# A post-norm decoder layer on eight cores: four-row interleaved stacks, edge rows on SyncE's queue, shifts turned on TensorE, a new order

## Chip, cores and metric

The program runs on all 8 NeuronCores of one Trainium2 chip. Each core takes 4 of the 32 batch entries (x is 256 tokens by 256 channels per entry), and the cores exchange nothing. The metric is the device time in microseconds of the slowest core; the kernel before took 171.16 us (median of 3 runs, 169.99 to 171.25).

## What is computed

Per batch entry the reference does three residual blocks, each followed by a layer norm without weights:

```python
# 1: causal self-attention, 16 heads of 16, scores through rank-32 projections
q_lr = einsum('bhtd,hdr->bhtr', q, Wq_lsr); k_lr = einsum('bhtd,hdr->bhtr', k, Wk_lsr)
scores = einsum('bhir,bhjr->bhij', q_lr, k_lr) / sqrt(32); causal mask; softmax; @ v; @ Wo.T + bo
# 2: cross-attention with 120 context rows, 8 heads' scale, mask after the softmax
# 3: r = sigmoid(xr @ W_r.T); k = square(relu(xk @ W_k.T)); out = r * (k @ W_v.T)
#    where xr, xk mix each token with the token before it
x = layernorm(x + block(x))          # after each of the three
```

## The kernel before, in words

Every engine runs a written order of stages, one string per engine (`SP_ORDER`, `PE_ORDER`, `ACT_ORDER`, `DVE_ORDER`, `POOL_ORDER`). A word such as `S1.3` is stage S of batch entry 1, part 3; an engine does its words strictly in that order and waits on semaphores inside each.

Precision comes from splitting: a float32 operand is cut into a rounded "high" part and a "low" remainder, and a product is the sum of three products. The head's stages `lsr0`, `bias0`, `fold0` (PE, L405 to L435) fold the rank-32 projections into Wq, `folded0` and `weight0.*` (DVE, L886 to L901) split the weights, and `xhi`/`xlo` split x (ScalarE L680, GpSimd L816). Then `q`, `k` and `v` (L480, L489) fill a PSUM bank each. ScalarE's `qhi`/`khi` (L688) and VectorE's `qlo`/`klo` (L935) turn a bank into the high and low halves of `parts`.

SyncE's `spread` (L341) copies `parts` from SBUF into `stack`. In `stack` the 16 channels of a head stand on the partition axis three times (high, high, low for the queries; high, low, high for the keys), on every third row of 48, with three edge rows and two shift rows behind them: 53 rows in each half of the 128 partitions. The edge rows carry the causal mask of 64-token blocks, so that one matmul gives masked scores. GpSimd's stage `rows` (L1109) loads them from DRAM once for each of the three ring buffers of `stack`.

Stage `S` (L523, with the inner causal triangle added at L536) computes scores with queries on the partition axis. VectorE's `max` (L957) takes row maxima; `neg` (L969 to L976) negates them, splits them into high and low and turns them with a 32x32 block transpose. SyncE's `maxima` (L350) writes the turned maxima to DRAM and `shift` (L359) reads them back into the two shift rows of `stack`. Stage `T` then computes the scores again, transposed and already shifted by the maxima; ScalarE's `exp` (L725) makes probabilities, and `PV` (L570) multiplies them with v. S and T fill two wide PSUM tiles by turns: each must wait until the user two before it has been read by `max` or `exp`.

The rest of an entry is `out`, `yhi`, `ylo`, `z`, `res` (first residual and its statistics, L1003 to L1012), `dev` (the power -0.5 on GpSimd, L1140), `norm` (VectorE, L1043), `xt`, `sc`, `smax`, `aexp`, `g`, `zz`, `ress`, `norm` part 1, `xx`, the token mixing `mixk` and `mixr`, `kf`, `relu`, `sq`, `ksq` (VectorE, L1077), `klow`, `rf`, `vf`, `gate`, `sum`, `stat`, `norm` part 2 and `store`. These products go by turns through two one-bank PSUM tiles `ps_m`. The words `warm` (L666) are matmuls on zeros; before the change 20 of them, of 4 matmuls each, stand in the last part of `PE_ORDER`.

## Time and profile before

| | |
|---|---|
| runs | 169.99, 171.16, 171.25 us |
| the profiled execution | 171.4 us, its slowest core (7) with a span of 169.2 us |
| spans of the 8 cores | 164.2 to 169.2 us; granted clock 0.941 (core 7) to 0.972 |
| busy in the span of core 7 | PE 139.9 us, PE weight loads 112.2, VectorE 119.7, ScalarE 64.5, GpSimd 40.4 |
| DMA | 14.0 MB, SyncE's queue 29.5% of 16 engines' span, GpSimd's queue 1.8% |
| spreads | 48 transfers of 128 KB |
| shift path | 8 writes of 16 KB to DRAM, 16 reads of 8 KB |
| chain that ended last | PE 35%, issue 22%, VectorE 16%, DMA 10%, GpSimd 9% |

The span is the time from the first to the last instruction of one core; the device time of the same execution is 2.2 us longer. "Busy" adds up instruction durations; matmuls overlap, so PE's share says how seldom it stood idle and not how near it is to its peak. The granted clock is a share of TensorE's 2.4 GHz.

### The profile page before, as it was taken

To read this page: it belongs to the slowest core of one execution; us is meant where nothing else is said; L and a number is where in the kernel's file an instruction comes from. 1 tells how busy PE (TensorE), PEld (TensorE's weight loads), DVE (VectorE), ACT (ScalarE), POOL (GpSimd) and SP (SyncE) were. 2 spreads that over 40 slices of the span, in tenths; PEclk is the share of its full clock that TensorE was granted. 3 is DMA by queue.
4 is the path that set the end of the run, shared out by engine and by line. 5 is a ranking of instruction groups with operands and counts; after the bars stand their busy time and mean duration, and the time that the engine had idled before them with its cause. 6 is when DMAs were issued, how large, how long until landed. Compare 5 with 4: busy or idle time off the path is not lost.

```text
span 169.2 us, 3564 instructions; the slowest of 8 cores (164.2 to 169.2 us)
## 1 busy us (share of the span) xinstructions
PE 139.9 (83%) x1300; PEld 112.2 (66%) x1300; DVE 119.7 (71%) x279; ACT 64.5 (38%) x121; POOL 40.4 (24%) x51
## 2 busy tenths in 40 slices
PE   0469299999299999999799999999978967889930
PEld 0459288678268675886567878697847956767830
DVE  3143921789347596777789978879998877788752
ACT  3101330201262560527524577754756116602500
POOL 0083323000110400301051215340181712511001
PEclk9999858999956995999999999999999999999996
DMA  4893467667967401064600030000100100110101
GB/s 79 210 269 88 143 187 187 99 167 201 248 155 205 90 10 31 10 188 122 166 12 0 4 99 1 8 4 14 52 2 20 46 2 0 33 35 0 62 0 62
DMA packets 12970, 14.00 MB, mean 83 GB/s; under 512 B 3770, under 2 KB 9786, under 8 KB 12923
## 3 DMA queue, kind: packets, MB, share of 16 engines
q1 hardware_dynamic: 12761, 13.28, 29.5%
q0 software_dynamic: 192, 0.49, 1.8%
q8 instruction: 10, 0.16, 0.5%
q14 instruction: 7, 0.06, 0.1%
HBM read 6.30 MB, written 1.18 MB: 44 GB/s over the span
## 4 chain that ended last, share of the span: by engine, by line
PE 35%; issue 22%; DVE 16%; DMA 10%; POOL 9%; ACT 4%; SPq 2%; POOLq 1%; DVEq 0%; ACTq 0%
PE ps_m L480 8%; PE ps_m L489 6%; PE ps_wide L523 5%; DVE row_max L957 5%; DMA stack<-shift_dram 4%; PE ps_o L570 2%; DMA yu<-in_lsr 2%; DMA stack<-parts 2%; POOL rstd L1140 2%; PE ps_wide L536 2%; PE ps_m L441 2%; PE ps_m L603 2%; DMA shift_dram<-shift_turned 2%; ACT p L725 2%; POOL yT_lo L822 2%
## 5 line engine op out<-in xcount | busy, mean ns | idle before, releaser
L957 DVE TENSOR_REDUCE row_max<-ps_wide 128x4 f32<-128x1024 f32 (+1 forms) x24 | 28.7, 1211 | 4.6 <-PE ps_wide L536 4.4
L523 PE MATMUL ps_wide<-stack 53*128 53x256 f32 (+3 forms) x256 | 27.6, 315 | 4.8 <-DMA stack<-shift_dram 3.1
L725 ACT ACTIVATE p<-ps_wide 128x1024 f32<-128x1024 f32 x24 | 24.3, 1026 | 15.6 <-PE ps_wide L536 15.5
L523 PEld LDWEIGHTS ps_wide<-stack 53*128 53x128 f32 (+1 forms) x256 | 18.6, 191 | 12.5 <-issue 7.0
L1140 POOL TENSOR_TENSOR rstd<-var,neg_half 128x2 f32<-128x2 f32 x12 | 9.2, 765 | 38.2 <-DVE var L1012 38.0
L816 POOL TENSOR_TENSOR xT_lo<-x_in,xT_hi 128x512 fp32r<-128x512 f32 x4 | 5.3, 1314 | 35.2 <-ACT xT_hi L680 35.2
L570 PE MATMUL ps_o<-p,v_pad 128*32 128x256 f32 (+1 forms) x256 | 13.2, 352 | 0.0
L666 PE MATMUL ps_m<-idle 128*128 128x256 bf16 x80 | 10.3, 273 | 2.3 <-DVE sum L1019 1.1
L822 POOL TENSOR_TENSOR yT_lo<-y32T,yT_hi 128x512 fp32r<-128x512 f32 x4 | 5.2, 1301 | 25.0 <-ACT yT_hi L731 25.0
L935 DVE SCALAR_TENSOR_TENSOR parts<-ps_m,bq_fold,parts 128x256 fp32r<-128x256 f32 x8 | 3.5, 473 | 10.5 <-ACT parts L688 10.5
L570 PEld LDWEIGHTS ps_o<-p,v_pad 128*32 128x32 f32 x256 | 7.8, 117 | 4.1 <-issue 0.9
L666 PEld LDWEIGHTS ps_m<-idle 128*128 128x128 bf16 x80 | 7.2, 98 | 4.3 <-DVE sum L1019 1.3
L480 PE MATMUL ps_m<-xT_hi,hi_Wq 128*128 128x256 f32 x16 | 6.1, 379 | 4.7 <-POOL xT_lo L816 3.1
L1003 DVE BATCH_NORM_STATS2 bn<-sum 128x6 f32<-128x256 f32 x24 | 9.0, 417 | 0.3
L828 POOL TENSOR_TENSOR x_res<-x_res,c 128x512 f32<-128x512 f32 x4 | 5.1, 1278 | 16.0 <-DMA x_res<-in_x 16.0
L688 ACT ACTIVATE parts<-ps_m,cols 128x256 fp32r<-128x256 f32 x8 | 3.4, 471 | 14.4 <-DMA stack<-parts 8.4
L688 ACT ACTIVATE parts<-ps_m,bq_fold 128x256 fp32r<-128x256 f32 x8 | 3.4, 471 | 13.1 <-PE ps_m L480 13.1
L1043 DVE TENSOR_SCALAR sum<-sum,mv,rstd 128x256 f32<-128x256 f32 x16 | 5.9, 408 | 3.0 <-POOL rstd L1140 3.0
L935 DVE SCALAR_TENSOR_TENSOR parts<-ps_m,cols,parts 128x256 fp32r<-128x256 f32 x8 | 3.5, 478 | 5.8 <-ACT parts L688 5.8
L480 PEld LDWEIGHTS ps_m<-xT_hi,hi_Wq 128*128 128x128 f32 x16 | 4.1, 254 | 5.4 <-issue 3.3
L775 ACT COPY x2T<-ps_m 128x512 f32<-128x512 f32 x4 | 2.3, 587 | 13.6 <-PE ps_m L468 13.6
L986 DVE STREAM_TRANSPOSE yu<-ps_o 128x512 f32<-128x512 f32 x8 | 5.7, 708 | 1.4 <-PE ps_o L570 1.4
(152 smaller groups left out, 369.6 us busy)
## 6 DMA issues: line engine op xcount, KB each, us to landing
stack<-parts SPq DMA_DIRECT2D x48, 128.0 KB, 3.0
x_in<-in_x_turned SPq DMA_DIRECT2D x4, 256.0 KB, 6.7
...
out_x<-sum SPq DMA_DIRECT2D x8, 128.0 KB, 1.8
...
```

Source lines behind the costliest of these rows:

```text
L480: last = nc.tensor.matmul(bank[:, a * T:(a + 1) * T], ww, ss, start=(e == 0), stop=(e == len(terms) - 1))
L489: last = nc.tensor.matmul(bank[:, j * C:(j + 1) * C], ss, ww, start=(e == 0), stop=(e == len(terms) - 1))
L523: nc.tensor.matmul(target[:, at_h:at_h + width], stack[slot_of(n)][r0:r0 + rows_n, left, h // 2, rows_at:rows_at + P], stack[slot_of(n)][r ...
L570: last = nc.tensor.matmul(ps_o[VW * j:VW * (j + 1), half, at_g + T - width:at_g + T], v_pad[slot_of(n)][:, tile, h, :], p[:, c, at_h:at_h ...
L666: nc.tensor.matmul(bank[:, 0:2 * P], idle[:, 0:P], idle[:], start=True, stop=True)
L688: last = nc.scalar.activation(parts[s][:, 0, a, :], bank[:, a * T:(a + 1) * T], ACT.Identity, bias=bias[a])
L725: nc.scalar.activation(p[:, c, :], wide_of("T", n, c)[:], ACT.Exp).then_inc(exp_done[c], 1)
L822: ops.tensor_tensor(yT[1][:], y32T[:], yT[0][:].bitcast(F32), ALU.subtract).then_inc(g_["yT_lo"], 1)
L935: last = nc.vector.scalar_tensor_tensor(parts[s][:, 1, a, :], bank[:, a * T:(a + 1) * T], bias[a], parts[s][:, 0, a, :].bitcast(F32), op0= ...
L957: nc.vector.tensor_reduce(row_max[:, half, :, j0:j0 + nj, tile], wide_of("S", n, c)[:].rearrange("p (g j w) -> p g j w", j=nj, g=2), AX_X, ...
L1003: last = nc.vector.bn_stats(bn[i][:, j, :], src[:, j, :])
L1140: nc.gpsimd.tensor_tensor(rstd[i][:], var[i][:], neg_half[:], ALU.pow).then_inc(rstd_done[i], 1)
```

## The change

- **Stack.** The channels stand on every fourth row of 64 per half (`KINDS = 4`): rows 0, 1, 2 of each four are the three copies, every fourth row is free for edge, ones and shift rows. All scores use 64 rows. A transfer now takes both halves, so a batch entry is spread by 6 transfers of 256 KB instead of 12 of 128 KB, issued in four words (high query, high key, low query, low key).
- **Edge rows.** `edges` loads five small rows; ScalarE's `edgesr` rounds and widens them into the last stack; GpSimd's `blank` fills each stack with zeros; SyncE's `rows` copies the edge rows from SBUF. For entry 3, which uses stack 0 again, `clear` zeroes the shift rows first.
- **Shifts.** `turn` transposes the maxima on TensorE into a `ps_m` bank, `turnc` copies them out on VectorE, and `shift` copies from SBUF straight into the stack. The DRAM tensor is gone.
- **Head.** q and k of entry 0 use other PSUM tiles (`ps_o`, `ps_wide`) and are split in halves; the loads have a new order; `warm` words of 8 and of 4 matmuls stand before and between the head's products.
- **Norms and squares.** `norm` parts 0 and 1 run on ScalarE (16 instructions, with a bias of minus mean times rstd that GpSimd makes in two small instructions), `ksq` runs on ScalarE; the last norm (`fin`) stays on VectorE.
- All five orders are new.

```diff
+KINDS = 4
+STACK_ROWS = KINDS * DH
+EDGE_ROW = STACK_ROWS - 4 * KINDS - 1
+ONES_ROW = EDGE_ROW + 3 * KINDS
+SPREAD = 3
 SP_ORDER = """
...
+    square0 lsr0 wq0 x0 wk0 x1 cols0 wx0 small0 edges0 wvo0 spread0 spread0.2 x2 spread0.1 rows0 spread0.3 res0 ctx1
+    wf0 spread1.1 spread1.3 spread1 spread1.2 rows1 rows2 shift0 x3 ctx0 whole0 shift0.1 spread2 spread2.2 spread2.1
...
 PE_ORDER = """
...
+    warm20.8 warm21.8 lsr0 fold0 warm22.8 q0 bias0 k0 wx0 warm4.4 q1 c0 k1 S0.2 S0 v0 S0.3 S0.4 v1 turn0 S0.5 S0.1 q2
+    k2 S1.3 S1 v2 turn0.1 T0 S1.2 pb0 S1.1 T0.2 kx0 T0.5 S1.5 k3 T0.3 T0.1 turn1 PV0 T0.4 S1.4 q3 S2 PV0.1 S2.2 S2.1
...
 ACT_ORDER = """
...
+    xhi0 xhi1 qhi0 qhi0.1 khi0 khi0.1 edgesr0 qhi1 khi1 xhi2 vpad0 vpad1 qhi2 khi2 vpad2 xhi3 exp0 exp0.2 kxc0 exp0.5
...
 DVE_ORDER = """
...
+    still0 zero0 lsrc0 folded0 weight0.1 biasc0 qlo0 klo0 qlo0.1 klo0.1 bvrep0 wxc0 weight0.2 weight0.3 qlo1 cc0
+    max0.2 max0 klo1 max0.3 neg0 max0.4 weight0.4 turnc0 max0.1 max0.5 neg0.1 qlo2 max1.3 klo2 max1 turnc0.1 max1.2
...
 POOL_ORDER = """
...
+    consts0 blank0 xlo0 blank2 xlo1 blank1 xlo2 xlo3 resc0 ylo0 dev0 xp0 ylo1 resc1 dev0.1 dev1 xrlo0 xp1 resc2 ylo2
...
+            def spread(n, part):
+                s, low = part % 2, part // 2
...
+                for w in (((0, 1), (0, 2)), ((2,), (1,)))[low][s]:
+                    sp.dma_start(stack[slot_of(n)][w::KINDS, s].bitcast(F32).rearrange("d j t -> d (j t)"),
+                                 parts[s][:, low].bitcast(F32).rearrange("p a t -> p (a t)")) \
+                        .then_inc(stack_loaded[s][slot_of(n)], 16)
...
+            def edge_rows(n, part):
+                sp.wait_ge(blanked[n], 1)
+                sp.wait_ge(edges_rounded, 2)
+                for g in range(2):
+                    r0 = 64 * g + EDGE_ROW
+                    sp.dma_start(stack[n][r0:64 * g + STACK_ROWS:KINDS].bitcast(F32).rearrange("p s j t -> p (s j t)"),
+                                 edges_at.bitcast(F32).rearrange("p s j t -> p (s j t)")).then_inc(rows_loaded[n], 16)
...
+            def load_shift(n, half):
                 sp.wait_ge(v_["shift_turned"], 2 * n + half + 1)
...
+                    sp.dma_start(stack[slot_of(n)][r0:64 * g + STACK_ROWS:KINDS, 0, 4 * half:4 * half + 4].bitcast(F32)
+                                 .rearrange("p j t -> p (j t)"),
+                                 shift_turned[16 * g:16 * g + 16, half, :]).then_inc(shift_loaded[slot_of(n)][half], 16)
...
+            def turn(n, half):
+                bank = bank_free("turn", n, half)
+                pe.wait_ge(v_["shift_lo"], 2 * n + half + 1)
+                nc.tensor.transpose(bank[0:BLOCK, 0:P], shift_parts[:, half].rearrange("p g w j i -> p (g w j i)").bitcast(F32), ident) \
+                    .then_inc(filled["f_turn"], 1)
...
+            def edgesr(n, part):
+                act.wait_ge(loaded["loaded_edges"], 16)
+                act.wait_ge(blanked[RING - 1], 1)
+                for s in range(2):
+                    nc.scalar.copy(edges_at[:, s], edge_raw[:, s:s + 1].to_broadcast([EDGE_ROWS, PAIRS, T])) \
+                        .then_inc(edges_rounded, 1)
...
+            def ksq(n, part):
+                act.wait_ge(a_["k_relu_done"], n + 1)
+                wait(act, v_["k_act_lo"], n)
+                nc.scalar.activation(flat(k_act_f32), flat(k_relu), ACT.Square).then_inc(v_["k_squared"], 1)
...
+            def turnc(n, half):
+                dve.wait_ge(filled["f_turn"], 2 * n + half + 1)
                 if n:
+                    dve.wait_ge(shift_loaded[slot_of(n - 1)][half], dma_count(n - 1, 2))
+                nc.vector.tensor_copy(shift_turned[:, half, :], bank_of("turn", n, half)[0:BLOCK, 0:P]) \
                     .then_inc(v_["shift_turned"], 1)
...
+            def blank(n, part):
+                nc.gpsimd.memset(stack[n][:].bitcast(F32).rearrange("p s j t -> p (s j t)"), 0.0).then_inc(blanked[n], 1)
...
                 nc.gpsimd.tensor_tensor(rstd[i][:], var[i][:], neg_half[:], ALU.pow).then_inc(rstd_done[i], 1)
+                if shifted(n, i):
+                    nc.gpsimd.tensor_scalar(neg_mean[i][:], mv[i][:, :, 0], -1.0, None, ALU.mult) \
+                        .then_inc(neg_mean_done[i], 1)
+                    pool.wait_ge(rstd_done[i], n + 1)
+                    pool.wait_ge(neg_mean_done[i], shifted_before(n, i) + 1)
+                    nc.gpsimd.tensor_tensor(neg_mr[i][:], neg_mean[i][:], rstd[i][:], ALU.mult).then_inc(neg_mr_done[i], 1)
```

## Rows read from the trace of the kernel before

**Rows 1.** Busy time by stage: PE, PEld, DVE, ACT, POOL, granted clock, DMA share, GB/s

```profile
0.00:29.20 29.20, 18.07 (x86) 16.48 (x86) 11.47 (x27) 5.43 (x10) 9.57 (x21) 0.88 0.63 166
29.20:45.90 16.70, 13.21 (x123) 10.13 (x123) 12.25 (x20) 2.89 (x8) 0.00 (x0) 1.00 0.74 178
45.90:120.00 74.10, 72.31 (x796) 54.68 (x798) 58.24 (x136) 39.07 (x67) 17.35 (x17) 0.93 0.27 68
120.00:152.00 32.00, 26.35 (x219) 22.39 (x220) 27.38 (x70) 13.49 (x32) 12.08 (x11) 1.00 0.05 18
```

**Rows 2.** Chain of waits, 5 to 14 us: start, duration, what

```profile
1.75 3.97 DMA yu<-in_lsr
...
7.65 0.98 PE ps_m L432 x4
...
11.31 0.69 DVE lo_Wq L892
...
12.12 2.08 PE ps_m L480 x8
```

**Rows 3.** Timeline of the head, in order of start

```profile
8.12 1.26 POOL L816 TENSOR_TENSOR xT_lo<-x_in,xT_hi 128x512 fp32r<-128x512 f32 x1 [7.67 <-ACT xT_hi L680]
...
10.96 0.31 POOL L1123 MEMSET mask_s<- 128x256 bf16 x1
...
14.37 0.29 POOL L1132 CAST identb<-square 128x128 bf16<-128x128 f32 x1
...
18.87 1.63 DVE L892 SCALAR_TENSOR_TENSOR lo_Wo<-p,hi_Wo 128x512 fp32r<-128x512 f32 x1
...
22.79 3.62 PE L441 MATMUL ps_m<-p 128*128 128x256 f32 x8
...
29.18 0.51 PE L523 MATMUL ps_wide<-stack 51*128 51x256 f32 x4
...
30.71 0.70 PE L454 MATMUL ps_m<-hi_Wo,yu 128*128 128x256 f32 x2 [0.24 <-ACT v_pad L709]
...
32.64 0.69 PE L456 MATMUL ps_m<-sum,ones_row 1*128 1x256 f32 x2
```

**Rows 4.** Chain of waits, 28 to 48 us

```profile
36.30 3.00 DMA shift_dram<-shift_turned
...
39.62 6.15 DMA stack<-shift_dram
...
45.91 0.66 PE ps_wide L523 x8
```

**Rows 5.** Stack transfers: issue min/median/max in ns; then KB and us to landing

```profile
L341 SPq DMA_DIRECT2D stack<-parts x48: 547/583/1212, 17.0 to 80.5; - x48
...
stack<-parts SPq DMA_DIRECT2D x48, 128.0 KB, 3.0
```

**Rows 6.** Busy time of the stretch behind the first T, columns as Rows 1

```profile
45.90:53.00 7.10, 6.95 (x43) 5.60 (x44) 4.29 (x8) 3.54 (x7) 1.27 (x1) 0.56 0.69 168
```

**Rows 7.** Groups of instructions by line and form: busy us, mean ns, idle before

```profile
L725 ACT ACTIVATE p<-ps_wide 128x1024 f32<-128x1024 f32 x24 | 24.3, 1026 | 15.6 <-PE ps_wide L536 15.5
L957 DVE TENSOR_REDUCE row_max<-ps_wide 128x4 f32<-128x1024 f32 x16 | 19.1, 1212 | 2.2 <-PE ps_wide L536 2.0
...
L1043 DVE TENSOR_SCALAR sum<-sum,mv,rstd 128x256 f32<-128x256 f32 x16 | 5.9, 408 | 3.0 <-POOL rstd L1140 3.0
...
L935 DVE SCALAR_TENSOR_TENSOR parts<-ps_m,cols,parts 128x256 fp32r<-128x256 f32 x8 | 3.5, 478 | 5.8 <-ACT parts L688 5.8
...
L688 ACT ACTIVATE parts<-ps_m,bq_fold 128x256 fp32r<-128x256 f32 x8 | 3.4, 471 | 13.1 <-PE ps_m L480 13.1
```

**Rows 8.** Timeline of entry 3's last stages

```profile
150.28 0.69 POOL L1140 TENSOR_TENSOR rstd<-var,neg_half 128x2 f32<-128x2 f32 x1 [3.98 <-DVE var L1012]
...
159.35 0.64 ACT L796 ACTIVATE k_act_hi<-k_relu 128x512 fp32r<-128x512 f32 x1
...
159.35 0.69 DVE L1077 TENSOR_TENSOR k_act_f<-k_relu 128x512 f32<-128x512 f32 x1 [1.11 <-ACT k_relu L791]
```

More of the change, by code:

```diff
@@ L199, in decoder_layer @@
         rstd = [sb(f"rstd{i}", [P, NT]) for i in range(3)]
+        neg_mr = [sb(f"neg_mr{i}", [P, NT]) for i in range(3)]
+        neg_mean = [sb(f"neg_mean{i}", [P, NT]) for i in range(3)]
         x1T = sb("x1T", [P, KC, T])
@@ L240, in decoder_layer, with shifted, shifted_before @@
         x1_ready, x2_ready = sem("x1_ready"), sem("x2_ready")
+        ON_ACT = [(stage, n, part) for stage, n, part in steps_of(ACT_ORDER) if stage in ("norm", "fin")]
+        def shifted(n, i):
+            return any(m == n and (part == i if stage == "norm" else i == 2) for stage, m, part in ON_ACT)
+        def shifted_before(n, i):
+            return sum(shifted(m, i) for m in range(n))
         x3_ready = [sem(f"x3_ready{j}") for j in range(NT)]
@@ L380, in _ @@
                       "x": lambda n, part: load_x(n), "spread": spread,
-                      "maxima": save_shift, "shift": load_shift, "res": lambda n, part: load_res(n),
+                      "edges": lambda n, part: load_edges(), "shift": load_shift, "rows": edge_rows, "clear": clear_shift, "res": lambda n, part: load_res(n),
                       "ctx": lambda n, part: load_ctx(n), "store": store}
@@ L497, in q @@
                 pe.wait_ge(g_["xT_lo"], n + 1)
-                rows_out_split(bank, "Wq", xT[slot_of(n)]).then_inc(filled["f_q"], 1)
+                for a in range(KC):
+                    half_out_split(half_of("q", n, a), "Wq", xT[slot_of(n)], a).then_inc(filled["f_q"], 1)
             def k(n, part):
-                bank = bank_free("k", n)
+                if n:
+                    bank_free("k", n)
                 if n == 0:
@@ L504, in k @@
                 pe.wait_ge(g_["xT_lo"], n + 1)
-                rows_out_split(bank, "Wk", xT[slot_of(n)]).then_inc(filled["f_k"], 1)
+                for a in range(KC):
+                    half_out_split(half_of("k", n, a), "Wk", xT[slot_of(n)], a).then_inc(filled["f_k"], 1)
             def v(n, part):
@@ L803, in tanh, with normalised, norm, fin @@
                 nc.scalar.activation(flat(r_tanh), bank_of("rf", n)[:], ACT.Tanh, scale=0.5).then_inc(a_["r_tanh_done"], 1)
-            stages = {"xhi": xhi, "qhi": qhi, "khi": khi, "vpad": vpad, "exp": exp, "yhi": yhi, "xtc": xtc,
+            def normalised(n, i, tiles):
+                src, dst, ready = ((sum1, x1, (x1_ready,) * NT), (sum2, x2, (x2_ready,) * NT), (sum3, x3, x3_ready))[i]
+                act.wait_ge(neg_mr_done[i], shifted_before(n, i) + 1)
+                if i == 1:
+                    wait(act, g_["sum3_done"], n)
+                    wait(act, filled["f_xx"], n)
+                for j in tiles:
+                    last = nc.scalar.activation(dst[:, j, :], src[:, j, :], ACT.Identity, bias=neg_mr[i][:, j:j + 1],
+                                                scale=rstd[i][:, j:j + 1])
+                last.then_inc(ready[tiles[-1]], 1)
+            def norm(n, i):
+                normalised(n, i, (0, 1))
+            def fin(n, j):
+                normalised(n, 2, (j,))
+            def ksq(n, part):
+                act.wait_ge(a_["k_relu_done"], n + 1)
+                wait(act, v_["k_act_lo"], n)
+                nc.scalar.activation(flat(k_act_f32), flat(k_relu), ACT.Square).then_inc(v_["k_squared"], 1)
+            stages = {"edgesr": edgesr, "norm": norm, "fin": fin, "ksq": ksq, "xhi": xhi, "qhi": qhi, "khi": khi, "vpad": vpad, "exp": exp, "yhi": yhi, "xtc": xtc,
                       "kxc": kxc, "vxc": vxc, "aexp": aexp, "anrm": anrm, "gc": gc, "xxc": xxc, "xkhi": xkhi, "xrhi": xrhi, "relu": relu,
@@ L1041, in norm, with fin @@
                     wait(dve, filled["f_xx"], n)
-                for j in range(NT):
+                for j in tiles:
                     last = nc.vector.tensor_scalar(dst[:, j, :], src[:, j, :], mv[i][:, j, 0:1], rstd[i][:, j:j + 1],
                                                    ALU.subtract, ALU.mult)
-                    if i == 2 or j == NT - 1:
-                        last.then_inc(ready[j], 1)
+                last.then_inc(ready[tiles[-1]], 1)
+            def norm(n, i):
+                normalised(n, i, (0, 1))
+            def fin(n, j):
+                normalised(n, 2, (j,))
             def smax(n, part):
@@ L1136, in dev @@
                 pool.wait_ge(var_done[i], n + 1)
[L1137 removed]
+                for ready in (x1_ready, x2_ready, *x3_ready)[i:i + (2 if i == 2 else 1)]:
+                    wait(pool, ready, n)
                 if n == 0:
```

245 lines of the change are left out of this document (122 added, 123 removed).

## The prediction

> **What bounds the kernel now.** I read the busy time by stage first [rows 1]. Four stretches show. Up to 29.2 us (the first S matmul [rows 3]) nothing of the attention has begun, and PE is busy 18.1 of 29.2 us. From there to 45.9 us (the first T [rows 4]) PE is busy 13.2 of 16.7. From 45.9 to 120 us PE is busy 72.3 of 74.1: here TensorE's order sets the pace. From 120 to 152 us VectorE (27.4 of 32) and the chain of entry 3 share it, and behind that entry 3's chain stands alone.
>
> The chain of waits says what ends each of the first two. In the head it is the load of the low-rank factors, then matmuls and splits up to q0 at 12.12 [rows 2]. Behind the first scores it is the way of the shifts: 3.00 us to DRAM, a wait for the queue, 6.15 us back, and T at 45.91 [rows 4]. PE's clock is the third thing: from 45.9 to 53.0 the granted clock is 0.56, nearly all of it at the lower level of 1.2 GHz, after the wait for the shifts [rows 6].
>
> So time taken out ahead of 45.9 us should be kept, as the work behind it is a full PE queue that moves forward as a whole.
>
> **The profiled execution** took 171.4 us with a span of 169.2; the median is 171.16, so the sum made against it holds for the median within 0.3 us.
>
> **Term 1, the first S (29.18 before).**
> - q0. The low-rank load is issued second instead of third, 0.5 us earlier, and the bias matmuls (0.98 us [rows 2]) leave the place ahead of `fold`: q0 could start at 12.12 - 0.5 - 1.0 = 10.6. GpSimd must also be there. Its constants ran from some 0.4 us before 10.96 to 14.66, 4.1 us [rows 3], and start now at 0.5, so end at 4.6. A blank is 128x4096 elements; the nearest row is a memset of 128x256 in 0.31 us [rows 3]. Between a start cost of a third of that and none, it is 3.4 to 5.0 us; I take 3.4, and 5.0 for the range. Then x's remainder, 1.26: done at 9.3 (10.9). q0 at 10.6.
> - Halves. q0's 12 matmuls take 1.4 us at full clock and 2.6 at half (eight took 2.08 [rows 2]). Bias and its copy 0.6 to 1.1, then four ScalarE halves of 0.47 [rows 7]: 14.6 to 16.2. I take 14.9, as the 20 warm matmuls fill the gaps.
> - `edgesr` writes 2 x 2048 elements a row; the 1024-element exp takes 1.03 [rows 7], so 2 x 1.9. Done at 18.7. `rows0` waits for it on SyncE, and the last query/key transfer (`spread0.3`) stands behind `rows0`: 2 + 1 issues of 0.58 and 3.0 to landing [rows 5] give 23.4.
> - The other branch: wx0 (3.62 at half clock, rows 3; about half at full), q1, VectorE's splits, the bias row c0 (30.71 to 33.33, 2.6 us [rows 3]), k1. It comes to 23.2.
> - So S at 23.4 instead of 29.2, **-5.8**. Its upper end is 28: half clock +1.5, slow blanks +1.0, and a 256 KB transfer that lands in 6.0, twice the row, +2.
>
> Contention is in this stretch too. VectorE's lo_Wo took 1.63 us beside a running GpSimd instruction, lo_Wq 0.69 without one [rows 3, 2]. The blanks run beside VectorE's splits; if they cost each of three splits that 0.94 us, S comes up to 2.8 later, +1 of it on the path. I take nothing, since the slow row stands beside a two-input GpSimd operation and a memset reads nothing.
> The Trainium skill (GPSIMD Engine Reference, Key points) says that GpSimd shares its SBUF interfaces with VectorE, with contention for VectorE instructions with two SBUF inputs; by that rule the blanks would cost the splits of Wk, Wv and Wo, and the sum would end about 2 us later.
>
> **Term 2, S to T (16.7 us before).** Now VectorE's order is the chain: seven maxima at 1.17 to 1.21 (8.3), klo1, qlo2, klo2 at 0.88 (2.6), one weight split (1.1), two `neg` (0.8), one `turnc` (0.3): 13.1 [rows 7], plus 0.7 ahead and 0.3 for a TensorE turn behind, 14.1. The turn waits for klo2's bank, so it is this chain and not the shift that holds T. The shift itself: SyncE is free of `spread1` and `rows2` at 32.0, one hop instead of two, landing in 2.7 to 6.15 us [rows 4, 5]: 34.7 to 38.2, beside 37.5. T at **37.5** instead of 45.9, so term 2 gives -2.6. The 24 fewer spread issues (14 us of SyncE at 0.58) lie inside this; if a 256 KB issue costs twice a 128 KB one, 1.2, SyncE's time is what it was and T moves 2 us.
>
> **Term 3, behind T.** v2 now stands ahead of it, -1.4. The slow spell: 7.1 us at 0.56 lose 3.1 against full clock [rows 6], 1.1 of them v2's own; -2.0. Seven turns more on PE, at 0.1 to 0.3 each [rows 2, 4]: +1.2. The edge and clear transfers lie on an idle queue. Wider contraction (64 rows for 51 or 53) moves no more columns: nothing.
>
> **Term 4, the end.** VectorE loses eight norms (0.82 a pair [rows 7]) and four squares (0.69 [rows 8]), 9.3 us. Up to 120 us that is cover, as PE is full. Behind 120 there are three norms and three squares, 4.5 us; with VectorE 86% busy I credit 2.6. Against it, on entry 3's chain: two small GpSimd instructions behind each rstd (0.69 [rows 8]), bounds 0.1 and 0.69 each, taken at 0.25, twice: +1.0; and `ksq` now follows `sq` on ScalarE, +0.6. Net -1.0.
>
> **Sum.** -5.8 - 2.6 - 1.4 - 2.0 + 1.2 - 1.0 = -11.6. My walk has each hand-over at its best; some 25 on the new path at 0.02 to 0.14 us, and new turn-taking waits on `ps_m`, take back an estimated 1.6. **-10.0, 161.4 us.**
>
> **Rivals.**
> - *The head is only half won* (0.18). A slow blank, contention, a 256 KB transfer that lands late, or a shift that queues behind 768 KB of weights and takes its 6.15 us [rows 4], put T at 41 to 43, 3 to 5 us earlier than before. For it: all of SyncE's stages stand in one order. 165 to 168 us.
> - *No change* (0.06). T comes early, but the loads of weights and contexts, or PE's clock, give it back: one more spell as in rows 6 costs 3, and missing fillers as much. 169.5 to 172.9.
> - *Slower* (0.09). ScalarE becomes the bound in 45.9 to 120. A norm stands in ScalarE's strict order behind GpSimd's power; whatever exp is behind it waits, the wide tile is not freed, and PE stops. ScalarE gets 9 us more work on 39 of 74 [rows 1]. If each of eight norms holds it for stats, power and two small steps, 2.7 us, that is 21 us, less the 10 won: 177 to 182. It decides from 1.3 us a norm on. Against it: exps have 15.6 us of idle time before them [rows 7], so there is slack of 0.65 an exp.
>
> **The numbers.** The forecast (0.67) has its own range, 158 to 165. Range for 8 in 10: 157 to 167.5, into the first rival. A change under 1% can't be told from none here. Faster by over 1%: 0.67 + 0.18 = 0.85. Same: 0.06. Slower: 0.09.
>
> **What would show it.** First S near 23.4, first T near 37.5, with VectorE and not a DMA as releaser; blanks of 3.4 us; a 256 KB spread issue near 0.6 us; PE over 95% busy from T to the last T; no clock near 0.5 in the 7 us behind the first T; norm to norm 0.5 us longer on entry 3; ScalarE's exps never a long releaser of PE. A first T behind 41, or PE idle behind a ScalarE norm, proves me wrong.

## The result, and the profile after

The changed kernel takes **175.86 us** (median of 4 runs, 175.62 to 176.06); the kernel before took 170.57 us beside it. The ratio is **1.031, 95% interval 1.025 to 1.037**: slower. The forecast was 161.4 us, 157 to 167.5, with 0.85 on faster. It was wrong.

A kernel has a second, slower state, in which the cores of one die have a lower granted clock, so every time below is the median of the executions outside it (one for e5 and e14, two for e3, e7, e8, e10, e13 and e17), while the profiled executions of e5, e8, e14, e16 and e17 are in it.

Where the time went is seen by three marks on TensorE. I take the start of the first mask matmul of an S tile (half a microsecond behind the first S matmul), of the first mask matmul of a T tile, and of the last one, as the timeline of each core has them, and the median over the 8 cores of a profiled execution. "Half clock" is the time of the profile's clock record at 1.2 GHz, from 40 to 150 us, median of the cores. The last column is the device time.

| kernel | first S | first T | last T | span | half clock | device time |
|---|---|---|---|---|---|---|
| before | 29.0 | 44.1 | 117.1 | 166.0 | 5.1 | 170.57 |
| changed | 29.7 | 49.3 | 122.3 | 171.7 | 13.7 | 175.86 |
| e5 small rows early | 31.0 | 47.2 | 116.8 | 165.9 | 6.8 | 167.91 |
| e10 spread first | 21.1 | 44.2 | 112.8 | 161.9 | 0 | 167.41 |
| e15 e10 with idle matmuls | 21.8 | 44.0 | 112.7 | 161.8 | 0 | **165.92** |
| e17 e15 with the blanks | 25.7 | 46.4 | 115.6 | 164.9 | 0 | 168.30 |

So the span is 5.7 us longer: +0.7 at the first S, +4.5 from there to the first T, +0.5 behind it. The head won nothing, the second stretch lost, and nothing of what terms 3 and 4 were to bring shows.

**The head.** Timeline of the changed kernel, slowest core (3): start, duration, engine, line, operation, out<-in, [idle before, and what ended it].

```profile
9.29 3.52 POOL L1213 MEMSET stack<- 128x4096 f32 x1
9.88 3.22 DVE L989 TENSOR_SCALAR hi_Wk<-p 128x512 fp32r<-128x512 f32 x1
13.13 1.63 DVE L992 SCALAR_TENSOR_TENSOR lo_Wk<-p,hi_Wk 128x512 fp32r<-128x512 f32 x1
15.79 2.16 SPq L380 DMA_DIRECT2D stack<-parts  x3
16.97 3.69 ACT L750 CAST stack<-sum 5x2048 fp32r<-5x2048 f32 x2
20.73 1.62 SPq L399 DMA_DIRECT2D stack<-stack  x2
22.45 1.40 SPq L380 DMA_DIRECT2D stack<-parts  x1
28.75 0.50 PE L586 MATMUL ps_wide<-stack 64*128 64x256 f32 x4 [3.34 <-DMA stack<-parts]
```

The first S, 29.18 in [rows 3], is at 28.75. The blank runs from 9.29 to 12.81, and VectorE's first part of the split of Wk, which starts beside it, ends at 13.10: 3.22 us (2.80 to 4.63 on the eight cores) for an operation that takes 0.42 where nothing runs beside it. The second part stands beside GpSimd's next operation, which ends at 14.21, and takes 1.63. The first parts of the spread are issued at 15.79. The fourth part waits in SyncE's order for `rows0`, and that for the copy of the edge rows on ScalarE (ends 20.66). Its issue starts at 22.45, and it lands 6.21 us behind that by the chain of waits (6.2 to 6.8 on the eight cores):

```profile
22.45 6.21 DMA stack<-parts
```

**S to T.** The same core, 35 to 49 us.

```profile
35.30 6.72 SPq L399 DMA_DIRECT2D stack<-stack  x4
37.88 0.27 DVE L1076 COPY shift_turned<-ps_m 32x128 f32<-32x128 f32 x1
42.07 5.05 SPq L407 DMA_DIRECT2D stack<-shift_turned  x2
43.68 0.67 PE L586 MATMUL ps_wide<-stack 64*128 64x256 f32 x4 [2.78 <-DMA stack<-stack]
49.01 1.11 PE L586 MATMUL ps_wide<-stack 64*128 64x128 f32 x8
```

Four small copies of edge rows (slots 1 and 2) keep SyncE from 35.30 to 42.02. S1.3 waits for the rows of slot 1, until 43.68; the shift, turned and copied by 38.15, is issued behind them, at 42.07, and its two issues hold the queue for 5.05. The first T, 45.91 in [rows 4], is at 49.01, behind S1 and v2. On this core TensorE reached it late enough not to wait; on the other seven it waited for the shift besides, 0.56 to 1.53 us. Core 4 has the longest of these waits, 9 us behind its turned shift (copied by 39.85):

```profile
48.87 0.67 PE L586 MATMUL ps_wide<-stack 64*128 64x128 f32 x8 [1.53 <-DMA stack<-shift_turned]
```

The two hops over DRAM took about as long: 36.30 to 45.91 [rows 4].

**Behind the first T.** Busy time by stage, columns as in [rows 1].

```profile
0.00:29.20 29.20, 20.50 (x118) 16.25 (x118) 14.76 (x29) 9.21 (x13) 16.16 (x19) 1.00 0.59 159
29.20:50.00 20.80, 17.99 (x144) 15.08 (x142) 13.88 (x22) 4.53 (x13) 1.27 (x1) 0.77 0.53 153
50.00:125.00 75.00, 73.87 (x782) 54.81 (x780) 53.23 (x122) 41.87 (x70) 18.12 (x24) 0.88 0.20 66
...
47.00:68.00 21.00, 21.00 (x149) 14.97 (x148) 8.98 (x15) 7.28 (x11) 2.48 (x2) 0.51 0.37 121
68.00:125.00 57.00, 55.87 (x653) 42.38 (x649) 45.32 (x110) 35.24 (x61) 15.63 (x22) 1.00 0.16 50
```

PE is 98% busy from T to the last T, as forecast, but for 21 us of that it is at half clock: 149 matmuls, 7 a us, against 11 a us behind 68. TensorE had been idle 2.8 us ahead of 43.68. Half clock lies ahead of T too: 0.77 from 29.2 to 50 here, where the kernel before has 1.00 from there to its first T [rows 1]. The median core has 6.8 us of it between first S and first T, which is 3.4 us of work and so most of the 4.5 lost there.

From the page, the blanks and the norms on ScalarE (line, engine, operation, count | busy, mean ns | idle before), and the spread's transfers (KB, us to landing):

```profile
L1213 POOL MEMSET stack<- 128x4096 f32 x3 | 10.5, 3514 | 0.0
L889 ACT ACTIVATE x<-sum,neg_mr,rstd 128x256 f32<-128x256 f32 x8 | 4.4, 596 | 9.2 <-POOL neg_mr L1250 5.5
stack<-parts SPq DMA_DIRECT2D x24, 256.0 KB, 3.3
```

### The profile page after: what moved, and what is told of

Same layout as the page of the kernel before. It is cut to its first block, busy times and chain, and to the rows that moved or that the text cites. A ratio compares the mean times of both kernels' runs of the same rounds, so it can differ in the third digit from the quotient of the medians.

```text
span 174.3 us, 3746 instructions; the slowest of 8 cores (170.3 to 174.3 us)
## 1 busy us (share of the span) xinstructions
PE 153.3 (88%) x1372; PEld 121.0 (69%) x1372; DVE 114.9 (66%) x259; ACT 78.8 (45%) x143; POOL 49.9 (29%) x64
## 4 chain that ended last, share of the span: by engine, by line
issue 38%; PE 31%; DVE 10%; POOL 8%; ACT 6%; DMA 4%; SPq 1%; POOLq 1%; DVEq 0%; ACTq 0%
PE ps_m L549 8%; PE ps_wide L586 4%; PE ps_m L735 4%; DMA stack<-parts 4%; PE ps_o L639 3%; POOL x_res L928 2%; ACT stack L750 2%; PE ps_m L682 2%; DVE hi_Wk L989 2%; POOL yT_lo L922 2%; POOL rstd L1244 2%; PE ps_wide L599 2%; PE ps_m L691 1%; PE ps_m L700 1%; DVE sum L1120 1%
## 5 line engine op out<-in xcount | busy, mean ns | idle before, releaser
L586 PE MATMUL ps_wide<-stack 64*128 64x256 f32 (+1 forms) x256 | 30.6, 344 | 6.5 <-DMA stack<-parts 3.3
L586 PEld LDWEIGHTS ps_wide<-stack 64*128 64x128 f32 x256 | 21.1, 216 | 14.6 <-issue 10.7
L735 PE MATMUL ps_m<-idle 128*128 128x256 bf16 x144 | 20.3, 296 | 1.3 <-DVE idle L976 1.0
L735 PEld LDWEIGHTS ps_m<-idle 128*128 128x128 bf16 x144 | 14.5, 106 | 4.9 <-DVE idle L976 1.0
L1213 POOL MEMSET stack<- 128x4096 f32 x3 | 10.5, 3514 | 0.0
L889 ACT ACTIVATE x<-sum,neg_mr,rstd 128x256 f32<-128x256 f32 x8 | 4.4, 596 | 9.2 <-POOL neg_mr L1250 5.5
L947 POOL TENSOR_TENSOR xr_lo<-dx,xr_hi 128x512 fp32r<-128x512 f32 x3 | 3.8, 1279 | 15.3 <-ACT xr_hi L862 15.3
L599 PE MATMUL ps_wide<-mask_t,identb 64*64 64x128 bf16 (+1 forms) x96 | 6.9, 277 | 0.0
L599 PE MATMUL ps_wide<-mask_s,identb 64*64 64x128 bf16 (+1 forms) x96 | 6.9, 277 | 0.0
L549 PE MATMUL ps_m<-hi_Wv,xT_hi 128*128 128x256 f32 x16 | 6.1, 382 | 0.0
```

The lines of the kernel that those rows point to most:

```text
L549: last = nc.tensor.matmul(bank[:, j * C:(j + 1) * C], ss, ww, start=(e == 0), stop=(e == len(terms) - 1))
L586: nc.tensor.matmul(target[:, at_h:at_h + width], stack[slot_of(n)][r0:r0 + STACK_ROWS, left, h // 2, rows_at:rows_at + P], stack[slot_of(n ...
L599: last = nc.tensor.matmul(o, identb[r, 64 * half:64 * half + 64], mask[r, 0:n, :], start=False, stop=True, skip_group_check=True)
L735: nc.tensor.matmul(bank[:, 0:2 * P], idle[:, 0:P], idle[:], start=True, stop=True)
L1213: nc.gpsimd.memset(stack[n][:].bitcast(F32).rearrange("p s j t -> p (s j t)"), 0.0).then_inc(blanked[n], 1)
```

## The experiments

Each group had its own runs of the kernel before: 170.03 us in the first, 168.50 in the second, 170.28 in the third, then 168.59 (e13, e14), 170.84 (e15, e16) and 170.78 (e17, e18).

### Three single steps of the changed kernel

**e2_rowsearly**: the copies for slots 0 and 1 ahead of the weights, slot 2 behind the shifts.

```diff
-  ... x2 spread0.1 rows0 spread0.3 res0 ctx1 wf0 spread1.1 ... spread1.2 rows1 rows2 shift0 x3 ctx0 whole0 shift0.1
+  ... x2 spread0.1 spread0.3 rows0 rows1 res0 ctx1 wf0 spread1.1 ... spread1.2 shift0 x3 ctx0 whole0 shift0.1 rows2
```

> The changed kernel with SyncE's order alone altered: spread0.3 goes ahead of rows0, rows1 comes directly behind rows0 (ahead of the weights wf0 and of spread1), rows2 goes behind shift0.1. The copies keep their 16 KB pieces. Theory A (rows1 and rows2 stand between spread1 and shift0): first T 3 to 6 us earlier, time 170 to 173. If instead the copies' slow pieces on the shared engines are the cost wherever they stand, T gains at most 2 us and the time stays at 174 to 176. Theory C: no change.

178.28 us (178.05 to 179.47), ratio 1.051 [1.043, 1.058]. A miss: first S 30.0, first T 49.3. The copies only moved ahead of the second spread.

**e3_blank**: GpSimd's order `consts0 blank0 xlo0 xlo1 blank2 blank1` for `consts0 blank0 xlo0 blank2 xlo1 blank1 xlo2`.

> The changed kernel with GpSimd's order altered: xlo1 goes ahead of blank2 and blank1, so no 3.5 us memset runs beside VectorE's split of Wk at 9.9 to 14.8. Theory: the memset made hi_Wk take 3.15 us and lo_Wk 1.64 where 0.5 and 0.77 stood before; both come back to under 0.8, and k0 starts near 12 instead of 14.8. Then if the head's length counts, the time falls by 1 to 3 us; if edgesr and the edge copies set the first S anyway, the first S stays at 28.7 and the time within 1 us of 175.9.

180.31 us (180.08 and 180.53), ratio 1.061 [1.057, 1.065]. A miss in the time, and a find in the trace (core 4): the split of Wk is short, and another VectorE operation now stands beside the blanks.

```profile
8.88 0.76 DVE L989 TENSOR_SCALAR hi_Wk<-p 128x512 fp32r<-128x512 f32 x1
11.54 6.97 POOL L1213 MEMSET stack<- 128x4096 f32 x2
13.83 0.47 DVE L1035 SCALAR_TENSOR_TENSOR parts<-ps_wide,cols,parts 128x256 fp32r<-128x256 f32 x1
...
14.29 4.37 DVE L1014 TENSOR_SCALAR yu<-square,cols 128x128 f32<-128x128 f32 x2
```

Two small operations that take 0.47 us together in the changed kernel take 4.37, until the blanks end at 18.51. The second parts of the query/key splits, which read PSUM, went through at 0.47 beside the same blanks. On three cores (3, 5, 7) the split of Wk was hit all the same. It began beside the remainder of x, ahead of the blanks, and was held through both; core 5:

```profile
9.87 7.89 DVE L989 TENSOR_SCALAR hi_Wk<-p 128x512 fp32r<-128x512 f32 x1
10.52 6.96 POOL L1213 MEMSET stack<- 128x4096 f32 x2
```

These three cores have their first S at 34.3 to 34.6, the other five at 27.4 to 28.8, and they are the slowest of the execution (177.0 to 178.3 us): that is where the time went.

**e4_norm_dve**: the norms 0 and 1 and `ksq` back on VectorE, at places between its neighbours.

> The changed kernel with norm 0 and 1 and ksq given back to VectorE at the places that answer to those of the kernel before (and without GpSimd's two small instructions behind the power). Theory A: everything behind the first T is PE's order up to 120 us, so the time changes by less than 1.5 us either way. Theory C (norms in ScalarE's strict order hold the exps and PE): the time falls by 3 to 6 us, to 170 to 173.

183.23 us (183.09 to 184.82), ratio 1.083 [1.071, 1.094]. Both expectations missed: in this kernel and these places the norms on ScalarE are worth 7 us. Half clock behind 40 us rose from 13.7 to 20.5 us, which makes 3.4 of the 7.

### The queue, the clock, one part alone

**e5_small_rows_early**: every fourth row from a small tile, ahead of the first spread; no large blanks, no copy on ScalarE.

```diff
-  khi0 khi0.1 edgesr0 qhi1
+  khi0 khi0.1 qhi1
-  small0 edges0 wvo0 spread0 ... rows0 spread0.3 ... rows1 rows2 shift0
+  small0 edges0 rows0 wvo0 rows1 spread0 ... rows2 spread0.3 ... shift0
+    for s in range(2):
+        sp.dma_start(stack[n][KINDS - 1::KINDS, s].bitcast(F32),
+                     edge_raw[:, s:s + 1].to_broadcast([P // KINDS, PAIRS, T])).then_inc(rows_loaded[n], 16)
```

> The changed kernel without its three large blanks, without the ScalarE copy of the edge rows, and with every fourth row of the stack (zeros and edge rows) copied in 1 KB pieces from a small tile ahead of the first spread. Theory QM (the blanks hold VectorE's splits, the 16 KB pieces of the edge rows hold the queue of SyncE and with it the shifts and x3): first S mask at 24 to 26 us (median of the cores; 29.7 in the changed kernel), first T mask at 41 to 44 (49.3), VectorE's split of Wk back at 0.5 us, whole kernel 166 to 170. Rival L (it is the landing of the 256 KB transfers, 6.2 us for the last one, that sets both): first S at 28 or later, first T at 46 or later, 171 to 175.

167.91 us in one execution, beside 168.50 for the kernel before: below the changed kernel, by how much one execution does not settle. First S (31.0) and first T (47.2) are as Rival L had them. The timeline (core 0) says why the head is late:

```profile
11.56 0.84 ACT L764 ACTIVATE parts<-ps_o,bq_fold 128x256 fp32r<-128x256 f32 x2 [1.44 <-DVE bq_fold L1005]
13.11 1.60 SPq L342 DMA_DIRECT2D p<-in_weights  x1
14.80 1.85 SPq L398 DMA_DIRECT2D stack<-sum  x2
16.75 4.43 SPq L380 DMA_DIRECT2D stack<-parts  x3
24.84 2.76 SPq L380 DMA_DIRECT2D stack<-parts  x1
```

The splits are ready at 12.4, 3 us earlier than in the changed kernel, but the weights of Wv and Wo and my rows stand ahead on SyncE, and issues of 0.6 us become 0.9 to 2.8.

**e6_small_pieces**: only the pieces of the edge copies, 1 KB instead of 16 KB, out of the raw rows, twice as many transfers. (A first form of it, e1_rows16, gave no time.)

> The changed kernel with the edge rows copied in 1 KB pieces (four transfers for a slot, out of the raw edges) instead of 16 KB pieces; blanks and order as they are. Theory Q (the 16 KB pieces hold the queue): the wait for the first shifts loses 3 to 5 us, first T mask at 45 to 46 (49.3), x3 arrives as much earlier, whole kernel 171 to 173. First S at 28.5 to 29.7, since the blanks stay. Rival (pieces do not matter, only the number of transfers ahead in the queue): first T at 49 to 51, 175 to 178.

177.32 us, ratio 1.038 [1.004, 1.073]; first T at 50.8. The theory of the large pieces falls: eight small copies hold the queue 9.26 us, where four large ones held it 5.6 to 6.7.

```profile
37.37 9.26 SPq L400 DMA_DIRECT2D stack<-sum  x8
46.67 2.03 SPq L408 DMA_DIRECT2D stack<-shift_turned  x2
```

**e7_warm_fill**: `k2 warm30.16 S1.3` for `k2 S1.3`.

> The changed kernel with 16 idle matmuls on TensorE between k2 and S1.3, where it now waits for ScalarE and the queue. Theory C (the idle stretch at 41 to 51 us brings the clock down, and that costs the rest of the loss): time at 1.2 GHz behind 40 us falls from 13.7 us (median core) to under 8, first T unchanged, first to last T shorter by 2 to 3 us, whole kernel 172.5 to 174.5. Rival (the clock falls for other reasons than this gap): low time stays at 12 to 16 us and the kernel at 175 to 178.

176.55 us, ratio 1.037 [1.002, 1.072]. Half clock behind 40 us 10.2 us on the median core, first to last T 70.4 instead of 73.0, but 20.5 us of half clock on the slowest core and the first T at 51.4. Inconclusive: the median core gained, the slowest did not.

**e8_only_turns**: the kernel before with the turns on TensorE, in the rotation of its two PSUM banks.

> The kernel before with one part alone of the change: the shifts are turned on TensorE and go to the stack in one transfer, without the way over DRAM. Theory T (the way over DRAM holds the first T in the kernel before): first S as before (29.0), first T mask at 40 to 41.5 instead of 44.1 (median core), whole kernel 166.5 to 169. Rival (the T's stand behind VectorE's maxima and splits anyway, or the turns wait for banks): first T at 43 to 45, 170 to 173.

180.53 us, ratio 1.060 [1.028, 1.093]. A miss: first T at 49.3 (44.1 before). The first turn took the bank that v1 had, v1 took k2's and so stood behind klo2, and with it S1 and q2. Half clock behind 40 us is 20.9 us.

### The order, and two more parts alone

**e9_rows_by_gpsimd** and **e10_spread_first**: both have no blanks and no copy on ScalarE; the first spread stands ahead of the weights, and c0 and v0 behind S0.3. They differ in who brings the fourth rows, GpSimd's queue (e9) or SyncE's (e10).

```diff
-  small0 edges0 rows0 wvo0 rows1 spread0 spread0.2 x2 spread0.1 rows2 spread0.3 res0 ctx1 wf0 spread1.1
+  small0 rows0 spread0 spread0.2 spread0.1 spread0.3 wvo0 x2 res0 ctx1 wf0 rows1 spread1.1
-  q1 c0 k1 S0.2 S0 v0 S0.3 S0.4
+  q1 k1 S0.2 S0 S0.3 c0 v0 S0.4
-  wxc0 weight0.2 weight0.3 qlo1 cc0 max0.2 max0 klo1 max0.3
+  wxc0 qlo1 klo1 max0.2 max0 weight0.2 weight0.3 cc0 max0.3
```

> The changed kernel without blanks and without the copy of the edge rows; every fourth row of the stack (zeros and edges) comes over GpSimd's own queue again, one transfer a slot, and SyncE's order has the four parts of the first spread ahead of the weights of Wv and Wo (c0 and v0 behind the first S's on TensorE, their weight splits behind two maxima on VectorE). Theory H (the head was lost to what stands ahead of the first spread on SyncE's queue and to the blanks, and behind it TensorE's queue moves forward as a whole): first S mask at 19 to 22 us (median core; 29.7 in the changed kernel, 31.0 with the small rows), first T at 39 to 43, whole kernel 162 to 167. Rival R (the 256 KB transfers and TensorE's own slow clock take it back): first S at 25 or later or first T at 45 or later, 168 to 173.

> The kernel with small rows early (e5) with one thing more: on SyncE's queue the rows of slot 0 and the four parts of the first spread stand ahead of the weights of Wv and Wo and of the rows of slots 1 and 2 (c0, v0 and their splits later, as in the run beside it). Theory H: first S at 21 to 24 us instead of 31.0, first T at 41 to 44, 164 to 168. Rival R: first S at 27 or later, 169 to 173. Against the run beside it this one has 1.5 MB more on SyncE's queue: 1 to 3 us later at the first S if bytes on that queue count, the same if they do not.

e9: 169.00 us, ratio 0.992 [0.988, 0.997]; first S 22.2, first T 45.8. e10: 167.41 (166.20 and 168.62) beside 170.28; first S 21.1, first T 44.2. The head came as theory H had it, 8.6 us earlier than in the changed kernel; the first T did not follow. Most of what is missing is one wait, by the waits of TensorE in e10, core 0 (engine, tile, line <- what it waited for: us, times, longest):

```profile
PE ps_m L501 <- DVE lo_Wo L990: 3.1, 1, 3.1
```

The stretch around it, same core, columns as before:

```profile
20.00:32.00 12.00, 6.77 (x36) 4.86 (x36) 6.04 (x8) 1.46 (x3) 1.26 (x1) 0.57 1.02 305
32.00:44.00 12.00, 12.00 (x111) 10.13 (x111) 9.94 (x18) 2.97 (x8) 0.00 (x0) 1.00 0.56 144
```

c0 waits for the split of Wo, whose load now stands behind the spread, and from 20 to 32 us TensorE does 36 matmuls at a clock of 0.57 while the transfers run at 305 GB/s.

**e11_only_norms**: the kernel before with norms 0 and 1 and `ksq` on ScalarE alone.

> The kernel before with one part alone: the norms of entries after the first and second residual and one square move from VectorE to ScalarE, with the two small GpSimd steps each. Theory N (VectorE is the fuller engine and its queue holds the entry behind the last T, as the run with the norms put back, 7 us slower than the changed kernel, says): 2 to 5 us faster, 165 to 168. Rival (term 4 of the prediction: what it saves ends up as 1 us): 168.5 to 170.5. Third: a ScalarE norm holds the exps, 173 or more.

173.18 us (173.07 to 173.58), ratio 1.016 [1.008, 1.024]: slower. First T as before, last T 4.6 us later. Waits of TensorE from 44 to 124 us (core 4; L824 is the norm):

```profile
PE ps_m L480 <- ACT sum L824: 2.1, 2, 1.4
PE ps_wide L535 <- ACT p L737: 0.9, 3, 0.5
```

and the busy time of that stretch; the clock is 0.91 where the same core had 0.98 in the kernel before (half clock behind 40 us 11.9 us on the median core, 5.1 before):

```profile
44.00:124.00 80.00, 75.28 (x809) 56.64 (x810) 59.44 (x132) 44.70 (x79) 19.67 (x27) 0.91 0.25 71
```

**e12_turns_own_bank**: the turns alone again, the first entry's in a PSUM tile that is idle then, so v1 keeps its place.

> The kernel before with the turns on TensorE alone as in e8, but the first entry's turns go into a PSUM bank that is idle then, so that v1 and q2 keep their banks and their places. Theory B (e8 lost because the turns took banks in the rotation and v1, S1.3 had to wait, not because of the transfer): first T mask at 42.5 to 44 us (44.1 in the kernel before, 49.3 in e8), whole kernel 168 to 171. Rival (turning on TensorE or the short transfer is itself slow): first T at 47 to 50, 175 to 181 as e8.

176.07 us, ratio 1.035 [1.026, 1.044]. First T at 43.5, as theory B says, 5.8 earlier than in e8, and without a wait for the shift; but 80 us from first to last T instead of 73. Half clock behind 40 us is 11.9 us instead of 5.1, which makes 3.4 of the 7. TensorE now waits for what VectorE does ahead of a turn (core 4):

```profile
PE ps_wide L518 <- DVE row_max L952: 2.7, 4, 1.0
PE ps_m L457 <- DVE shift_parts L965: 1.1, 1, 1.1
PE ps_m L475 <- DVE shift_turned L972: 0.3, 1, 0.3
```

### What of the head is what, and where it goes

**e13_blanks_kept**: the orders of e10 in the changed kernel, with blanks, copy and large pieces as they are. `rows0` waits for the copy on ScalarE here and so stays ahead of `spread0.3` alone.

> The changed kernel with its three blanks, its copy of the edge rows on ScalarE and its 16 KB pieces as they are, but with the orders of e10: the first spread ahead of the weights of Wv and Wo on SyncE's queue, c0 and v0 behind the first S's. It tells apart what of e10's head (first S at 21.1 us instead of 29.7) is the order of the queue and what is the blanks and the edge copy. Theory O (the order alone): first S at 21 to 23.5, kernel 168 to 171. Theory B (blanks and edge copy hold VectorE and ScalarE ahead of the last part of the spread): first S at 26 to 29, kernel 172 to 176.

176.78 us (176.19 and 177.38); first S at 30.7, later than either theory. The order alone gives nothing. The median first T is at 54.1; c0 stands behind S0.3 here too, and what else holds it was not taken apart.

**e14_t_early**: e10 with the first T ahead of k2 and S1, c0 and v1 behind S0.1, the second spread ahead of `rows1` and `wf0`.

```diff
-  q1 k1 S0.2 S0 S0.3 c0 v0 S0.4 v1 turn0 S0.5 S0.1 q2 k2 S1.3 S1 v2 turn0.1 T0 S1.2
+  q1 k1 S0.2 S0 S0.3 S0.4 turn0 S0.5 v0 S0.1 q2 turn0.1 c0 v1 T0 k2 S1.3 S1 v2 S1.2
```

> The kernel e10 (168.07 us) with the stretch from first S to first T in a new order: c0, with its wait for the split of Wo, and the other matmuls of the first entry behind S0.5, so that TensorE does not stand from 25.5 to 28.7 us; the first T ahead of k2 and S1; the weights of the last layer and the rows of slots 1 and 2 behind the second spread on SyncE's queue. Theory P (the gain of the head was given back because c0, v0 and the weights' splits stood between S and T): first T mask at 34 to 39 us instead of 44.2 (median core), whole kernel 162 to 167. Rival (the work is only moved behind the first T, where TensorE is full): first T early, but last T at 111 to 114 as in e10, and 166 to 170.

167.87 us in one execution, no better than e10. First T at 41.8, last T at 116.3 in the profiled one (171.55 us): the rival's shape. Its core 0 ran at half clock throughout its second stretch:

```profile
20.00:26.00 6.00, 3.60 (x36) 2.34 (x36) 4.57 (x7) 1.46 (x3) 1.27 (x1) 0.69 0.82 294
26.00:49.00 23.00, 21.02 (x94) 16.82 (x96) 7.70 (x15) 3.40 (x8) 0.00 (x0) 0.50 0.60 179
```

**e15_e10_warm**: e10 with idle matmuls in two gaps: `k1 warm30.8 S0.2 S0 S0.3 warm31.28 c0`.

> The kernel e10 with 8 idle matmuls on TensorE ahead of its first S and 28 behind S0.3, where it stands for 3 us until Wo is split. Theory C (TensorE's gaps at 19 to 22 and 25 to 29 us bring its clock to half, and c0, v0 and the scores behind them then run at half speed): the half-clock time between 20 and 40 us falls from 7 to 10 us to under 4, first T at 41 to 43 instead of 44.2, kernel 1 to 3 us below e10 (165 to 167). Rival (the clock falls for another reason, or idle matmuls do not hold it): half-clock time and the kernel as e10, within 1 us.

**165.92 us (165.73 to 166.20), ratio 0.972 [0.969, 0.974]** against the kernel before: it beats both kernels. Half clock from 20 to 40 us fell from 8.5 to 3.4 us on the median core, as theory C has it. The first T did not move (44.0), against that theory, and the median span is e10's, but the slowest core takes 163.9 us instead of 166.8. The row of the first gap, to be laid beside e10's:

```profile
20.00:32.00 12.00, 10.47 (x72) 7.49 (x70) 6.14 (x8) 1.46 (x3) 1.26 (x1) 0.72 1.00 303
```

**e16_c0_late**: e15 with c0 behind S1.3, its split behind the last maximum, v2 behind the first T, 16 idle matmuls in the second gap instead of 28, the second spread ahead of `rows1` and `wf0`.

> The kernel e15 with c0 behind S1.3 and its weight split behind the last maximum of the first entry, v2 behind the first T, and the second spread ahead of the rows of slot 1 and of the last layer's weights on SyncE's queue. Theory P (S to T is held by c0 and by the transfers that stand ahead of the second spread): first T mask at 36 to 40 us, kernel 162 to 166. Rival (full clock lost again, or VectorE's eleven maxima and splits are the chain anyway): first T at 41 or later, 166 to 170.

169.08 us (167.94 to 169.66), 0.986 [0.980, 0.992]: first T 42.0, last T 116.7. 3 us above e15.

**e17_blanks_alone**: e15 with the three large blanks and GpSimd's order of the changed kernel.

> The kernel e15 with one thing put back: GpSimd writes the whole of the three stack slots with zeros, in the order of the changed kernel (the rows are written a second time by the small pieces; the copy of the edge rows on ScalarE stays away). Theory M (a GpSimd blank of 3.5 us holds the VectorE instruction that runs between SBUF and SBUF beside it until it ends): VectorE's first part of the split of Wk takes 3 us instead of 0.65, the first spread starts 2 to 3 us later, first S at 23.5 to 25 instead of 21.8, kernel 167 to 170. Rival (the blanks cost nothing, the copy of the edge rows and the 16 KB pieces were all of it): first S within 0.7 us of e15, kernel 165 to 166.5.

168.30 us (168.27 and 168.32), 0.985 [0.980, 0.991]; first S at 25.7 instead of 21.8. Theory M, with the first S above its upper end. The one core where the split of Wk began early enough not to be held (core 1: 8.21, 0.42 us) has its first S at 23.7, the earliest of the eight. Core 0 shows the hold and what follows it; in e15 the same core has 0.42 us for the split, k0 at about 11.5 and q1 at 15.47.

```profile
9.12 3.98 DVE L988 TENSOR_SCALAR hi_Wk<-p 128x512 fp32r<-128x512 f32 x1 [0.38 <-DMA p<-in_weights]
9.29 3.53 POOL L1212 MEMSET stack<- 128x4096 f32 x1
14.82 0.58 PE L534 MATMUL ps_wide<-xT_hi,hi_Wk 128*128 128x256 f32 x1 [3.30 <-DVE lo_Wk L991]
21.91 0.39 PE L534 MATMUL ps_m<-xT_hi,hi_Wq 128*128 128x256 f32 x1 [0.35 <-DVE wx_fold L1018]
```

**e18_v2_behind_t**: e15 with `S1 turn0.1 T0 v2 S1.2` for `S1 v2 turn0.1 T0 S1.2`.

> The kernel e15 with v2 behind the first T instead of ahead of it, nothing else. Term 3 of the prediction took 1.4 us for v2 only as a shift of work between two stretches: then the first T comes 1.4 us earlier (42.6 instead of 44.0), the last T at the same time, and the kernel stays within 0.7 us of e15 (165.8). Rival (TensorE stands behind the first T for exps, and v2 fills that gap): kernel 1 to 2 us faster, 164 to 165. Third (v2's late end holds PV or the banks): slower by 1 us or more.

169.94 us, 0.993 [0.986, 0.999]: the third case, 4 us above e15, though the first T came 1.8 us earlier (42.2). The spans and granted clocks of its cores fall into two groups:

```profile
core 1: 166.4 us, clock 0.956
core 2: 160.3 us, clock 0.989
...
core 5: 168.3 us, clock 0.927
core 6: 161.7 us, clock 0.990
```

Cores that keep their clock take 160 to 162 us, as in e15, so on them v2 did only move, as expected; four others (1, 3, 4, 5) have half clock behind 46 us, 6.8 to 13.7 us of it. The device time is that of the slowest core, so one order that lets some cores fall costs the whole of it. e16 and e14 have the same shape, first T early and T to last T 4 to 6 us longer. Why v2's two places differ in this was not found.

## Why the prediction was wrong

**Term 1 (first S at 23.4, -5.8): the step that failed.** Measured +0.7. Three of its sizes were off.
- "If they cost each of three splits that 0.94 us ... I take nothing, since ... a memset reads nothing." The blanks have the size forecast (3.51 for 3.4), but a VectorE operation between SBUF and SBUF that stands beside one does not slow down, it is held until GpSimd's instruction ends: 3.22 instead of 0.42 us in the changed kernel, 4.37 instead of 0.47 and up to 7.89 in e3, 3.98 in e17. Put back alone, the blanks cost 3.9 us at the first S and 2.4 in the time (e17, 168.30, against e15, 165.92, each beside its own runs of the kernel before). The bound came from two rows of the kernel before that I misread. Beside them stood

```profile
11.33 0.31 POOL L1124 MEMSET mask_t<- 128x256 bf16 x1
...
18.49 1.45 POOL L816 TENSOR_TENSOR xT_lo<-x_in,xT_hi 128x512 fp32r<-128x512 f32 x1 [3.84 <-ACT xT_hi L680]
```

lo_Wo's 1.63 us [rows 3] end at 20.50, 0.56 behind the end of that second GpSimd instruction (19.94): it was a hold already, and not a price of 0.94 a split. And lo_Wq's 0.69 us [rows 2] are not "without one": a memset ran beside it, but one of its inputs is in PSUM. The Trainium skill (GPSIMD Engine Reference, Key points) tells of contention with VectorE instructions "in a 2-port perf mode or with two SBUF inputs", and the prediction took the second half alone. The operations that the blanks held have one SBUF tensor as input; the split from SBUF takes 0.42 us where the same one from PSUM takes 0.69, which fits the first half, but no run here shows the mode itself. The value that I had by the second half, 2 us, was nearer than mine.
- `edgesr` took 3.69 us for the 3.8 forecast and ended at 20.66, 2.0 behind 18.7, as the held split had pushed its start; the issues of the two row copies took 0.6 more than forecast. The last part then took 6.21 from the start of its issue where the walk (the stages of a queue added up in their order) had 0.58 + 3.0 [rows 5]: 2.7 more. Together that is the 5.3 us between 23.4 and 28.75. With edge copies just ahead, this part takes 6.2 to 6.8 in the changed kernel and 6.0 to 6.5 in e13; without them 2.8 to 5.3 (e9, e10, e15, where it is issued 3 to 8 us earlier). Median landing is 3.3. My upper end had 6.0.
- That a queue holds an issue: 0.58 us [rows 5] was taken for each. The spread's first issues are of that order (2.16 for three, 1.17 for two), but the last took 1.40 and four row copies 6.72, and in e5 three parts take 4.43 and one 2.76.

The arithmetic of the walk was possible: without blanks, edge copy and weights in the way the first S comes at 21.1 to 22.2 (e9, e10, e15), and the order without the other two gives nothing (e13). e13 has the edge copy, the large pieces and the blanks together, e17 the blanks alone: 30.7 and 25.7 against 21.1 and 21.8. So, if the parts add, of some 9.6 us in the head about 4 are the blanks and the rest is edge copy and copies of rows on SyncE; these two were not taken apart.

**Term 2 (S to T 14.1 us): failed too.** Measured 19.6 (19.5 on the median core). "SyncE is free of `spread1` and `rows2` at 32.0" was 42.0 in the trace, and from this two waits follow: S1.3 for slot 1's rows, 2.8 us, and the shift, whose issues then hold the queue 5.05 us. "It is this chain and not the shift that holds T" failed with it: on seven of eight cores the shift landed last, 0.6 to 1.5 us behind TensorE. The first rival had this mechanism, "a shift that queues", at a lower price. With no copies in its way the direct shift does what was forecast, but there is little to win: T at 43.5 with it (e12), 44.1 with the way over DRAM. The third part is the clock, which the term left out: half clock for 6.8 of the 19.5 us, 3.4 us of work. On core 3 v0 and v2 stand in it, 0.41 us a matmul instead of 0.28. TensorE's strict order, with c0, v0, v1 and v2, I had not walked. e10, where c0 too stands between S and T, shows its weight: a first S 8.6 us earlier moved the first T 5.1, and c0's wait is 3.1 us.

**The premise "time taken out ahead of 45.9 us should be kept, as the work behind it is a full PE queue": half right.** It was kept where the order behind the first T stayed the same: from first T to end of span e10 and e15 take 117.7 to 117.8 us, e17 118.5, e13 117.3. Where work moved over that line it was lost (e14, e16, e18: 121.5 to 124), in part as work that takes its time elsewhere, in part by the clock. And half clock comes on top of the order: the changed kernel has the order of e10 behind T and takes 122.4.

**Term 3 (-1.4 -2.0 +1.2).** "No clock near 0.5 in the 7 us behind the first T" failed: 0.51 from 47 to 68 us on the slowest core. Median half clock rose by 8.6 us, which is 4.3 us of work lost. With no half clock there, the same part takes 117.8 (e15) instead of the 121.9 of the kernel before, and the sum of terms 3 and 4 was -3.2. That fits the mechanism, cancelled by the clock in the changed kernel; the single sizes in it were not measured. "The edge and clear transfers lie on an idle queue" failed: 6.72 us, with the shift and x3 behind them. The turns are not 1.2 us on PE: alone they cost 5 us and more (e12), 3.4 of it by half clock and the rest as waits.

**Term 4 (-1.0).** Its sign depends on the order around it: 2.9 us slower alone in the old order (e11), 7 faster in the new one (e4), and in both half clock rises by 6.8 us, which is 3.4 us of work. In e11 TensorE waits 2.1 us for the norms and 0.9 for exps; it is the mechanism of my slower rival, at 3 us where that had 21. In the changed kernel TensorE waits 0.5 to 1.0 us for the norms and up to 1.4 for exps behind the first T. So the kernel is slower, but not by that rival.

What is open: why one core's clock falls after a gap where another's does not, in the same execution (half clock is 4.3 of the 5.3 us lost, by the estimate above, so this is the larger part); and how the 5 us of edge copy and rows on SyncE divide.
